# Loading fc's first half in two quarters ahead of the tokens, and making its second half in two steps, in a macaron block on one core

## The edit

w_fc's first half is loaded as two quarters, one from each issuing queue, both ahead of the tokens on theirs; its second half is issued from SyncE's queue ahead of proj. ScalarE's magnitudes of the first half wait for each quarter. Step `signs 1` now makes only the sums and scales of the second half; its comparisons are a new step `signs 4`. In the list, the blocks of fc's second half (3 to 5) and proj's (6, 7) move from ahead of the first quad to behind it, with 8 to 10 behind the second quad; z and the first tokens' turn move ahead of proj's magnitudes (`signs 2`); the load and the statistics of the second half of batch 0 move ahead of those comparisons; 12 filler products become 4. The places in the later parts ("full", "last") shift by small amounts.

```diff
     "first": {
-        -67.3: [("stats", "A", 0, 0)],
-        -65.9: [("signs", "A", 0, 0)],
-        -63.6: [("factors", "A", 0, 1)],
-        -60.3: [("norm", "A", 0, 0)],
-        -58.9: [("factors", "A", 0, 0)],
-        -57.3: [("signs", "A", 0, 1)],
-        -56.6: [("weights", "A", 0, 0)],
-        -50.9: [("fetch", "A", 0, 2)],
-        -49.3: [("weights", "A", 0, 1)],
-        -47.9: [("load", "A", 1, 0)],
-        -46.9: [("signs", "A", 0, 2)],
-        -46.6: [("turn", "A", 0, 0)],
-        -45.3: [("weights", "A", 0, 2)],
-        -44.6: [("signs", "A", 0, 3)],
-        -44.3: [("warm", "A", 0, 6)],
-        -43.9: [("warm", "A", 0, 6)],
-        -42.6: [("z", "A", 0, 0)],
-        -41.9: [("load", "A", 1, 1)],
-        -41.3: [("factors", "A", 0, 2), ("load", "A", 0, 0)],
-        -38.9: [("load", "A", 0, 1)],
-        -38.6: [("weights", "A", 0, 3)],
-        -38.3: [("weights", "A", 0, 4)],
-        -36.9: [("weights", "A", 0, 5)],
-        -35.9: [("split", "A", 0, 0)],
-        -12.3: [("split", "A", 0, 1)],
-        -7.9: [("stats", "A", 0, 1)],
-        -6.6: [("norm", "A", 0, 1)],
-        -5.6: [("weights", "A", 0, 6)],
-        -3.6: [("weights", "A", 0, 7)],
-        0.1: [("weights", "A", 0, 8)],
-        0.4: [("weights", "A", 0, 9)],
-        0.7: [("weights", "A", 0, 10)],
-        1.1: [("turn", "A", 0, 1)],
-        1.4: [("stats", "A", 1, 0)],
...
+        -54.3: [("stats", "A", 0, 0)],
+        -51.9: [("signs", "A", 0, 0), ("factors", "A", 0, 1), ("warm", "A", 0, 4)],
+        -46.6: [("norm", "A", 0, 0)],
+        -45.6: [("factors", "A", 0, 0), ("signs", "A", 0, 1)],
+        -45.3: [("load", "A", 0, 0), ("weights", "A", 0, 0)],
+        -44.9: [("weights", "A", 0, 1)],
+        -44.6: [("turn", "A", 0, 0)],
+        -43.9: [("load", "A", 1, 0)],
+        -43.6: [("factors", "A", 0, 2)],
+        -43.3: [("stats", "A", 0, 1), ("signs", "A", 0, 4), ("weights", "A", 0, 2)],
+        -42.9: [("load", "A", 0, 1), ("z", "A", 0, 0)],
+        -41.3: [("signs", "A", 0, 2), ("fetch", "A", 0, 2)],
+        -37.6: [("signs", "A", 0, 3)],
+        -32.9: [("split", "A", 0, 0)],
+        0.1: [("weights", "A", 0, 3)],
+        0.4: [("split", "A", 0, 1), ("load", "A", 1, 1), ("weights", "A", 0, 4), ("weights", "A", 0, 5),
+             ("stats", "A", 1, 0)],
+        0.7: [("norm", "A", 0, 1)],
+        1.7: [("weights", "A", 0, 6)],
+        3.7: [("weights", "A", 0, 7)],
+        4.1: [("norm", "A", 1, 0), ("weights", "A", 0, 8), ("weights", "A", 0, 9), ("weights", "A", 0, 10)],
+        4.4: [("turn", "A", 0, 1), ("weights", "A", 0, 11)],
...
@@ WEIGHTS
-            "fc0": (flat(fc_in[:, 0:HT // 2, :]), w_fc[:, 0:HT * D // 2]),
+            "fc0": (flat(fc_in[:, 0:HT // 4, :]), w_fc[:, 0:HT * D // 4]),
+            "fc0b": (flat(fc_in[:, HT // 4:HT // 2, :]), w_fc[:, HT * D // 4:HT * D // 2]),
...
-            fetch(sp, ("fc0", "u", "proj", "W1", "rows"))
+            fetch(sp, ("fc0", "u", "fc1", "proj", "W1", "rows"))
...
+            fetch(act, ("fc0b", "v"))
             act.dma_start(X[0][0][:, :, :], x[0].rearrange("(p c) d -> p c d", p=P)[:, 0:GC, :])\
                 .then_inc(x_loaded[0][0], 16)
-            fetch(act, ("v", "fc1"))
...
-                        act.wait_ge(loaded["fc0"], 16)
                         for t in range(HT // 2):
+                            if t % (HT // 4) == 0:
+                                act.wait_ge(loaded["fc0b" if t else "fc0"], 16)
...
-                        else:
-                            for t in range(t0, t1):
-                                last = nc.vector.tensor_scalar(fc_below[:, t - t0, :], fc_in[:, t, :],
...
+                            last.then_inc(signs_done, 1)
+                    elif s.name == "signs" and s.number == 4:
+                        t0, t1 = HT // 2, HT
+                        for t in range(t0, t1):
+                            last = nc.vector.tensor_scalar(fc_below[:, t - t0, :], fc_in[:, t, :],
+                                                           fc_low[:, t:t + 1], None, ALU.is_lt)
+                        last.then_inc(below_done, 1)
+                        dve.wait_ge(below_done, 1)
+                        for t in range(t0, t1):
+                            last = nc.vector.scalar_tensor_tensor(fc_in[:, t, :], fc_in[:, t, :],
+                                                                  fc_half[:, t:t + 1], fc_below[:, t - t0, :],
+                                                                  ALU.is_gt, ALU.subtract)
                         last.then_inc(signs_done, 1)
```

More of the change, by code:

```diff
@@ L120 @@
         44.4: [("pool", "C", 0, 3)],
[2 rows of a table removed]
[2 rows of a table added]
     },
     "full": {
-        -20.3: [("load", "A", 3, 0)],
-        -3.6: [("stats", "B", 1, 0)],
-        -1.6: [("norm", "B", 1, 0)],
+        -19.6: [("load", "A", 3, 0)],
+        -3.9: [("stats", "B", 1, 0)],
+        -1.9: [("norm", "B", 1, 0)],
         -0.3: [("stats", "A", 2, 1)],
         0.1: [("turn", "B", 1, 0)],
-        1.1: [("load", "A", 3, 1)],
         1.4: [("norm", "A", 2, 1)],
+        3.4: [("load", "A", 3, 1)],
         4.1: [("stats", "B", 1, 1)],
@@ L133 @@
         4.4: [("turn", "A", 2, 1)],
-        4.7: [("hidden", "B", 1, 0, 1), ("hidden", "B", 1, 0, 0)],
-        5.1: [("norm", "B", 1, 1)],
-        5.4: [("score", "B", 1, 0)],
+        4.7: [("hidden", "B", 1, 0, 0)],
+        5.1: [("hidden", "B", 1, 0, 1)],
+        5.4: [("norm", "B", 1, 1), ("score", "B", 1, 0)],
         6.1: [("z", "A", 2, 1)],
-        7.4: [("turn", "B", 1, 1)],
-        8.4: [("stats", "D", 0, 0)],
-        8.7: [("hidden", "B", 1, 1, 1), ("hidden", "B", 1, 1, 0)],
@@ L141 @@
-        9.1: [("norm", "D", 0, 0)],
-        9.4: [("score", "B", 1, 1)],
-        10.1: [("peak", "B", 1, 0)],
-        12.4: [("turn", "D", 0, 0), ("crest", "B", 1, 0)],
[L145 to L150, removed]
-        17.4: [("mix", "C", 1, 3)],
-        17.7: [("stats", "A", 3, 0)],
-        18.7: [("mix", "C", 1, 4), ("turn", "D", 0, 1)],
@@ L154 @@
-        19.7: [("norm", "A", 3, 0)],
-        22.1: [("z", "D", 0, 1)],
-        24.4: [("turn", "A", 3, 0), ("mix", "C", 1, 5), ("mix", "C", 1, 6), ("mix", "C", 1, 7)],
-        26.4: [("total", "C", 1, 0)],
[L158 to L165, removed]
@@ L166 @@
-        39.7: [("base", "C", 1, 3)],
+        7.7: [("turn", "B", 1, 1)],
+        8.1: [("stats", "D", 0, 0)],
+        8.7: [("hidden", "B", 1, 1, 0)],
+        9.4: [("hidden", "B", 1, 1, 1), ("norm", "D", 0, 0), ("score", "B", 1, 1)],
+        10.4: [("peak", "B", 1, 0)],
+        12.4: [("turn", "D", 0, 0), ("crest", "B", 1, 0)],
+        13.1: [("exp", "C", 1, 0)],
+        13.7: [("mix", "C", 1, 0), ("mix", "C", 1, 1), ("mix", "C", 1, 2)],
+        14.7: [("z", "D", 0, 0)],
+        15.7: [("stats", "D", 0, 1), ("stats", "A", 3, 0)],
@@ new lines @@
+        16.4: [("norm", "D", 0, 1)],
+        17.4: [("mix", "C", 1, 3)],
+        17.7: [("norm", "A", 3, 0)],
+        19.4: [("turn", "D", 0, 1)],
+        21.4: [("z", "D", 0, 1)],
+        22.4: [("mix", "C", 1, 4)],
+        24.1: [("turn", "A", 3, 0), ("mix", "C", 1, 5)],
+        24.4: [("mix", "C", 1, 6), ("mix", "C", 1, 7)],
+        26.4: [("total", "C", 1, 0)],
+        27.1: [("spread", "C", 1, 0)],
+        27.4: [("base", "C", 1, 0)],
+        27.7: [("base", "C", 1, 1)],
+        28.1: [("pool", "C", 1, 0), ("pool", "C", 1, 1)],
@@ L167 @@
+        29.1: [("gate", "C", 1, 0)],
+        29.7: [("z", "A", 3, 0)],
+        31.7: [("base", "C", 1, 2)],
+        32.1: [("gate", "C", 1, 1)],
         40.1: [("pool", "C", 1, 2)],
+        44.1: [("gate", "C", 1, 2)],
+        44.4: [("base", "C", 1, 3)],
         45.7: [("pool", "C", 1, 3)],
-        46.1: [("gate", "C", 1, 2)],
-        47.1: [("gate", "C", 1, 3)],
+        47.4: [("gate", "C", 1, 3)],
     },
     "last": {
[6 rows of a table removed]
[6 rows of a table added]
         2.7: [("hidden", "B", 1, 0, 0), ("hidden", "B", 1, 0, 1)],
@@ L479, in macaron @@
         loaded = {name: sem(f"loaded_{name}") for name in (
-            "fc0", "fc1", "u", "v", "proj", "W1", "Wc", "rows")}
+            "fc0", "fc0b", "fc1", "u", "v", "proj", "W1", "Wc", "rows")}
         memset_done, const_done, vector_chain, scalar_chain = (
@@ L810, in do @@
                                                                       ALU.is_gt, ALU.mult)
-                        else:
-                            for t in range(t0, t1):
-                                last = nc.vector.tensor_scalar(fc_below[:, t - t0, :], fc_in[:, t, :],
-                                                               fc_low[:, t:t + 1], None, ALU.is_lt)
-                            last.then_inc(below_done, 1)
-                            dve.wait_ge(below_done, 1)
-                            for t in range(t0, t1):
-                                last = nc.vector.scalar_tensor_tensor(fc_in[:, t, :], fc_in[:, t, :],
```

(4 more changed lines are left out.)

## The program it belongs to

```python
def _bitlinear(x, w_latent):
    scale = clip(mean(abs(w_latent), axis=1, keepdims=True), 1e-05, None)
    tern = clip(round(w_latent / scale), -1.0, 1.0)
    return x @ (tern * scale).T

def _L0_ffn_ref(x, fast_b, w_fc, w_proj, u, v, gate):      # w_fc 1024x256, w_proj 256x1024
    h = _bitlinear(x, w_fc) + gate * (x @ v.T @ fast_b.T @ u.T)
    r = maximum(h, 0.0)
    return _bitlinear(r * r, w_proj)

# x: 8 x 1024 x 256, float32
x = x + 0.5 * _L0_ffn_ref(_layernorm(x), ...)
x = x + _L0_attn_ref(_layernorm(x), ...)     # tanh scores, cumulative softmax mean, tanh output
x = x + 0.5 * _L0_ffn_ref(_layernorm(x), ...)
```

## Where the time went without the edit

| | |
|---|---|
| median of 3 runs | 780.26 us |
| the profiled execution, its time | 780.2 us |
| its span in the trace | 778.4 us |
| TensorE busy | 758.5 us (97%) |
| VectorE busy | 646.7 us (83%) |
| ScalarE busy | 577.5 us (74%) |
| GpSimd busy | 75.8 us (10%) |
| granted TensorE clock | 0.999 |
| fc's first half, issue to landing | 6.1 us |
| fc's second half, issue to landing | 8.7 us |

### Its profile

The page is one execution under the profiler, slowest core; times in us unless marked ns, Lnnn a source line. Parts: engine busy times, 40 slices in busy tenths (PEclk is TensorE's granted clock), DMA queues, the critical chain, the costliest instruction groups (busy, mean ns, idle before and its releaser), DMA issues.

```text
span 778.4 us, 13752 instructions
## 1 busy us (share of the span) xinstructions
PE 758.5 (97%) x4724; PEld 643.6 (83%) x4724; DVE 646.7 (83%) x1640; ACT 577.5 (74%) x1025; POOL 75.8 (10%) x125
## 2 busy tenths in 40 slices
PE   4899999999999999999999999999999999999997
PEld 4688888888888888888888888898888888888886
DVE  6668888987898878988789887898879899989755
ACT  5798757777777777876887767977778775767985
POOL 4101100100010000101010010110101010000000
PEclk9999999999999999999999999999999999999999
DMA  5402000000110001100011001000000000000001
GB/s 179 156 1 82 1 2 1 1 2 1 55 55 1 1 1 55 55 2 0 1 55 56 0 1 48 34 2 1 1 28 29 1 1 1 20 9 29 28 28 54
DMA packets 8405, 21.01 MB, mean 27 GB/s; under 512 B 896, under 2 KB 1296, under 8 KB 8336
## 3 DMA queue, kind: packets, MB, share of 16 engines
q1 hardware_dynamic: 8016, 19.08, 7.0%
q10 hardware_dynamic: 320, 1.07, 0.4%
HBM read 11.75 MB, written 8.39 MB: 26 GB/s over the span
## 4 chain that ended last, share of the span: by engine, by line
PE 93%; DVE 3%; DMA 2%; ACT 1%; issue 1%; POOL 0%; SPq 0%; DVEq 0%; ACTq 0%; POOLq 0%
PE bank L1095 31%; PE bank L1075 30%; PE bank L1129 10%; PE bank L1114 6%; PE bank L1052 6%; PE bank L1084 5%; PE bank L1063 4%; DMA X<-in_x_dram 1%; DMA fc_in<-in_w_fc_dram 1%; ACT r L736 1%; DVE xn L872 0%; PE bank L1136 0%; DVE Y L956 0%; DVE fc_in L818 0%; PE bank L1122 0%
## 5 line engine op out<-in xcount | busy, mean ns | idle before, releaser
L1095 PE MATMUL bank<-projT,r2h 128*128 128x256 f32 x1024 | 254.2, 287 | 0.3 <-DVE r2l L891 0.3
L1095 PE MATMUL bank<-projT,r2l 128*128 128x256 f32 x1024 | 246.6, 279 | 0.0
L736 ACT ACTIVATE r<-bank,fc_scale 128x512 f32<-128x512 f32 x256 | 157.1, 689 | 101.1 <-PE bank L1084 88.7
L891 DVE TENSOR_TENSOR r2l<-r,r2h 128x512 fp32r<-128x512 f32 x256 | 173.6, 686 | 69.8 <-ACT r L746 69.1
L1095 PEld LDWEIGHTS bank<-projT,r2h 128*128 128x128 f32 x1024 | 192.6, 188 | 17.6 <-issue 11.6
L1075 PE MATMUL bank<-xh,fcT 128*128 128x512 f32 x512 | 203.3, 397 | 0.0
L1075 PE MATMUL bank<-xl,fcT 128*128 128x512 f32 x512 | 202.2, 395 | 0.0
L1095 PEld LDWEIGHTS bank<-projT,r2l 128*128 128x128 f32 x1024 | 192.5, 188 | 2.3
L746 ACT ACTIVATE r<-r 128x512 f32<-128x512 f32 x256 | 162.0, 633 | 8.1
L743 ACT ACTIVATE r2h<-r 128x512 fp32r<-128x512 f32 x256 | 160.2, 626 | 0.0
L1075 PEld LDWEIGHTS bank<-xl,fcT 128*128 128x128 f32 x512 | 96.1, 188 | 20.5
(11 more groups left out here) (119 smaller groups left out, 932.0 us busy)
## 6 DMA issues: line engine op xcount, KB each, us to landing
out_dram<-X SPq DMA_DIRECT2D x32, 256.0 KB, 2.2
X<-in_x_dram SPq DMA_DIRECT2D x15, 512.0 KB, 4.7
proj_in<-in_w_proj_dram SPq DMA_DIRECT2D x1, 1024.0 KB, 9.8
X<-in_x_dram ACTq DMA_DIRECT2D x1, 512.0 KB, 6.4
fc_in<-in_w_fc_dram SPq DMA_DIRECT2D x1, 512.0 KB, 6.1
fc_in<-in_w_fc_dram ACTq DMA_DIRECT2D x1, 512.0 KB, 8.7
X<-in_Wc_dram SPq DMA_DIRECT2D x1, 512.0 KB, 3.7
rows_in<-in_rows_dram SPq DMA_DIRECT2D x1, 384.5 KB, 10.3
```

The costliest lines, as they stand in the source:

```text
L736: nc.scalar.activation(r[t % QUAD][:, :], work[s.bank][:, :], ACT.Relu, scale=fc_scale[:, s.j:s.j + 1]).then_inc(relu_done, 1)
L891: nc.vector.tensor_tensor(r2l[t % R2][:, :], r[t % QUAD][:, :], r2h[t % R2][:, :].bitcast(F32), ALU.subtract).then_inc(r2l_done, 1)
L1095: last = nc.tensor.matmul(acc[c // 2][:, (c % 2) * D:(c % 2 + 1) * D], half[t % R2][:, c * P:(c + 1) * P], projT[:, s.j, :], start=(s.j == ...
```

## Timing with the edit

Change in run time: +0.14%.

| | median | runs | ratio to before |
|---|---|---|---|
| before | 780.33 us (779.89 to 780.74) | 20 | |
| changed | 781.47 us (780.62 to 782.15) | 20 | 1.0014, 95% interval 1.0007 to 1.0020 |

The change costs 1.1 us: 0.14%, small, but outside the noise. The profiled execution took 781.69 us (before: 780.2), its span is 780.0 us (before: 778.4).

A forecast was written before the change was run, and what follows sets the result against it. TensorE, busy in 97% of the span, was taken as the bound. First down product +1.0 us, minus 0.44 for W1's block, gave +0.6, taken as +0.2 for overlap: 780.5 us, 8 times in 10 between 777.7 and 782.6 us.

The forecast's parts named there:

- a difference within 0.2%: Whole kernel: time within 0.2% of the one before, chance 0.45; faster by more 0.30, slower by more 0.25.
- a relu that starts earlier: Kernel start: the first relu begins near 23.4 instead of 28.23 us, 4.8 us earlier.
- a gain given back before the first down product: ScalarE, first relu to tenth weight copy: 14.1 us against 8.24 before, so first down product at 37.5, 1.0 us later.
- the tokens' later landing: Kernel start, VectorE: the tokens' statistics, which began at 7.23 us, begin about 1 us later.
- the first transposes: Kernel start, TensorE: the first transposes are pushed from 11.69 us to about 12.4.
- the three steps: VectorE before the first relu: statistics 1.8, second half's signs 3.1, z sum 0.75, 5.7 us in all.
- W1's block: TensorE: this 0.44 us of work is already done before the first down product, so it is subtracted from the loss.
- the discount: Final sum: part of the ScalarE work overlaps, so +0.2 us was taken instead of +0.6 us.

## Looking back

### Why the prediction was nearly right, and where its steps missed

The prediction was 780.5 us, with a difference within 0.2% as the likeliest case; 781.47 us came out, against 780.33 before, 0.14% more. The outcome lies inside the range given, on its slow side, and the shape of the argument held: a relu that starts earlier, and a gain given back before the first down product. The sizes were off, and two of the misses partly cancelled: the first relu came 1.87 us later than predicted, and ScalarE's work from there to the first down product was over-counted by 0.65 us. So the first down product came at 38.72 us instead of the predicted 37.5.

**The main cause: the first tokens queue behind fc's second quarter and v.** With the new loads alone in the old order of work the kernel took 781.64 us, a ratio of 1.0018 (1.0009 to 1.0027). With the new order of work and the old loads it took 780.49 us, ratio 1.0003 (0.9994 to 1.0012). And with one edit to the changed kernel, the tokens issued first on ScalarE's queue and the second quarter and v behind them, it took 780.40 us, ratio 1.0002 (0.9994 to 1.0011), where the changed kernel has 781.47, ratio 1.0014 (1.0007 to 1.0020). The two intervals still touch, but the traces go the same way: with the tokens first, their statistics began at 7.09 us and the first down product at 37.45, 1.27 us earlier than in the changed kernel. Fc's first half did land sooner (ScalarE's magnitudes start at 4.94 us instead of 6.94), but VectorE's list has the tokens' statistics ahead of fc's signs, and the statistics began at 9.23 us instead of 7.23. The signs could have begun at 7.74 us, when ScalarE was through with what they read. The load that was made faster had slack, and the one that was pushed back had none.

**The size of that delay was missed.** The prediction took 1 us for the tokens' later landing, and 0.7 for the first transposes; it was 2.00 and 1.67 us. Two things add up: the issue moved from 0.79 to 1.70 us, and from issue to landing the transfer took 7.5 us instead of 6.4. On this mechanism the Trainium skill, in "DMA: Bandwidth & Descriptors", section "Queues, rings and completion order", says that the queues of SyncE and ScalarE are rings on the same 16 DMA engines, that an engine takes the descriptors of a ring in order, and that it takes turns between the rings. The traces agree on the order within a queue: with the quarter and v ahead, the tokens' reader began at 9.23 us and the quarter had landed 4.3 us after its issue at 0.79; with the tokens ahead, their reader began at 7.09 us and the quarter's at 8.00. No run here separates how the engines take turns. Not everything behind the quarters came later: u and v, issued at 1.2 us in both kernels, now stand behind 256 KB in their queues instead of 512 and landed 2.0 us sooner (4.6 and 4.4 us after their issue instead of 6.6 and 6.4). Of the loads that work was waiting for, the tokens alone lost.

**A step that was left out: the bank of z.** The prediction had the second token statistics, the signs of fc's second half and the z sum in a row on VectorE behind the split of the first tokens, and the first relu right behind them, at 23.4 us; it came at 25.27. The split of the first tokens into a high and a low part ended at 18.37 us instead of 17.5, but the three steps took 5.2 us instead of 5.7, so the z sum ended at 23.55 us, only about 0.35 later than the prediction's own terms give (17.5 + 5.7 = 23.2). The rest, 1.5 us, lies behind the z sum. The banks go round by four, and the fourth up product of the first quad takes the bank in which z stands. It had waited 1.7 us when it began at 23.61 us, and it took 1.20 us, and the first part of the visit, which adds z, 0.48, before the relu could begin. With the z sum put ahead of those signs, and nothing else changed, the first relu came 1.64 us earlier, 0.49 of it from an earlier landing in that execution and about 1.1 from the edit; ScalarE's own work, the signs of proj, then held the relu.

**The step that held: ScalarE gives the gain back.** The prediction counted 14.1 us of ScalarE work from the first relu to the copy that lets the first down product go: two quads of relus, four tiles of squares, seven weight copies that used to be done before. It was 13.45 us, against 8.24 before the change, and ScalarE was busy for 13.01 of the 13.45. It is a chain of fixed length: 13.45 us in the changed kernel, 13.45 with the later parts of the list put back, 13.45 with the tokens issued first, 13.46 with the old loads and filler products in a gap of TensorE, 13.43 with the z sum first. With the old loads and no fillers it was 14.37, and there TensorE's clock was at half for part of it. That is why a relu 2.96 us earlier gave a down product 2.25 us later (13.45 - 8.24 - 2.96 = 2.25), and why the new order of work won nothing measurable even with the old loads.

**The sum.** Of the 2.25 us, 0.44 are W1's block, done ahead as the prediction said, and 0.2 come back later: 1.6 us, the difference of the spans. The difference of the medians is 1.1 us. The profiled execution (781.69 us) lies above the median of its kernel, and its tokens were the latest of the four profiled executions with these loads (statistics from 9.23 us, against 8.60, 8.74 and 8.89). The prediction counted +0.6 us and took off 0.4 for work that overlaps. What was left, +0.2 us, was short by about 1 us, and the discount had no row behind it: ScalarE was busy for nearly the whole of its chain.

### What to carry to other kernels

Before a load is moved up, look at what each load's first reader waits for: the start of a kernel is paid for by the load whose reader is the head of an engine's list, and a load that is moved up can push back the one that it passes (here 1.1 us of the delay was a longer transfer, and 0.9 a later issue). Work that is moved behind the first useful product is not hidden if it lands in the queue of an engine that already paces the next one: add up that engine's work between the two gates, as a chain of fixed length. And when steps are reordered, follow round which step used each bank last, since a product can inherit a wait from the step that last used its bank.

### What the runs showed of the hardware

- The landing of one and the same load varies by more than half of the 1.1 us that was measured here: with the same loads the tokens' statistics began at 8.60, 8.74, 8.89 and 9.23 us in the profiled executions of four kernels. With the old loads it was 7.23, 7.39 and 7.55 us in three.
- The granted clock can fall in a gap of an otherwise dense kernel. In one execution of the new order of work with the old loads TensorE was busy for 1.88 of the 4 us from 24 us on, and the clock was then 0.50 between 29 and 31 us (1.2 of 2.4 GHz); the up products were 0.43 us apart instead of 0.23, and 16 of them took 5.10 instead of 3.74 us. The Trainium skill, "TensorE: Matmul & The Clock Gate", part 1, names these two levels and lets the recent activity of TensorE decide between them. The trace agrees on the levels. On what decides, these rows leave it open: in the changed kernel TensorE was busy for 2.49 us of the same 4, with the z sum first for only 1.50, and in both the clock stayed at 1.00. So the busy time of such a stretch alone does not tell whether the clock will fall.
- The first eight transposes took 1.94 us in each of the eight kernels, and eight of the same shape later on 1.03 to 1.10 us, with a granted clock of 1.00 shown for both. So a shown clock of 1.00 in the first microseconds does not mean that the transposes run as fast as later; what slowed them is not shown.
